# Two feed-forward tiles ahead of the last output groups, and the last blocks' sums inside the last product

## What was changed

In each local layer, w1 tiles 0 and 1 are now issued behind the last context product and ahead of the eight last output groups; tile 2, which reuses PSUM tensor 3, waits for the last output sum instead of tile 0. In the last half of layer 1, the sums of row d - 1 of blocks 2 and 3 (four matmuls) are issued behind the w2 pair of row d, and row 7's behind everything. Block 3's sums get PSUM tensor 0 and its moments the tile R2, so ScalarE makes both means before both inverse roots and VectorE runs through the rows of both blocks without the moments in between.

```diff
-    tensor_stats(k, e, "fl", 2)
-    e.wait_ge(*k.s.w2res.at(1, 1, 15))
-    tensor_stats(k, e, "fl", 3)
...
+def ln_moment(k, tag, t):
+    return k.R2[:, :] if (tag, t) == ("fl", 3) else k.RS[:, 2, :]
...
+def tensor_stats_row(k, e, tag, t, d):
+    total, squares = ln_banks(k, tag, t)
+    e.wait_ge(*k.s.lsq.at(tag, t, d))
+    sq = soft_square(k, tag, t, d) if tag == "ln1" else ln_squares(k, t)[:, d, :]
+    e.matmul(total, k.SMB[:, 0, :], hf_block(k, t, d), start=d == 0, stop=d == 7)
+    return e.matmul(squares, k.SMB[:, 0, :], sq, start=d == 0, stop=d == 7)
+
+def tensor_last_stats(k, e, d):
+    for t in (2, 3):
+        mm = tensor_stats_row(k, e, "fl", t, d)
+        if d == 7:
+            mm.then_inc(*k.s.lst.tick("fl", t))
...
     for n in (NLG, NLG + 1):
         tensor_local_context(k, e, v, l, n - 2)
-        for g in LPLAN[l][n]:
-            tensor_local_group(k, e, v, l, g)
+    for i in range(2):
+        tensor_ffn_tile(k, e, l, 0, i)
+    for g in LPLAN[l][NLG + 1]:
+        tensor_local_group(k, e, v, l, g)
...
+def tensor_ffn_tile(k, e, l, th, i):
...
+    if 60 * th + i >= 3:
+        e.wait_ge(*ffn_free(k, l, th, i))
+    elif i == 2:
+        e.wait_ge(*k.s.res.at("l", l, 3, 7))
...
 def tensor_ffn(k, e, l):
-    e.wait_ge(*k.s.res.at("l", l, 3, 7))
+
     for th in range(2):
-        for i in range(2 * NK):
+        for i in range(0 if th else 2, 2 * NK):
...
+            if (l, th, half) == (1, 1, 1) and d > 0:
+                if d == 1:
+                    e.wait_ge(*k.s.lapply.at("fl", 1, 7))
+                tensor_last_stats(k, e, d - 1)
+    if l == 1:
+        tensor_last_stats(k, e, 7)
...
-    vector_ln_block(k, e, "fl", 2)
-    vector_ln_block(k, e, "fl", 3)
+    for t in (2, 3):
+        vector_ln_var(k, e, "fl", t)
+    for t in (2, 3):
+        for d in range(0, 8, 2):
+            vector_ln_apply(k, e, "fl", t, (d, d + 1))
...
     for t in (2, 3):
         scalar_ln_mean(k, e, "fl", t)
+    for t in (2, 3):
         scalar_ln_scale(k, e, "fl", t)
```

More of the change, by code:

```diff
@@ L551, in tensor_program @@
         tensor_ffn(k, e, l)
-    tensor_stats(k, e, "fl", 2)
-    e.wait_ge(*k.s.w2res.at(1, 1, 15))
-    tensor_stats(k, e, "fl", 3)
 def ln_banks(k, tag, t):
-    i = 1 if (tag, t) in (("ln1", 0), ("fl", 3)) else 2
+    if (tag, t) == ("fl", 3):
+        return k.bank(0, 1), k.bank(1, 1)
+    i = 1 if tag == "ln1" else 2
     return k.bank(i, 0), k.bank(i, 1)
+def ln_moment(k, tag, t):
+    return k.R2[:, :] if (tag, t) == ("fl", 3) else k.RS[:, 2, :]
 def ln_before(tag, t):
@@ L596, in tensor_stats @@
 def tensor_stats(k, e, tag, t):
-    total, squares = ln_banks(k, tag, t)
     before = ln_before(tag, t)
@@ L605, in tensor_stats @@
     for d in range(8):
[L606 to L609, removed]
+        mm = tensor_stats_row(k, e, tag, t, d)
     mm.then_inc(*k.s.lst.tick(tag, t))
+def tensor_stats_row(k, e, tag, t, d):
[9 more added lines that the diff above has]
+            mm.then_inc(*k.s.lst.tick("fl", t))
 def tensor_dense(k, e):
@@ L839, in tensor_local_context @@
     mm.then_inc(*k.s.ctxd.tick("l", l, n))
+def tensor_ffn_tile(k, e, l, th, i):
+    kk, half = i // 2, i % 2
+    aw = w1_width(kk)
+    w = w1_view(k, th, kk)
+    if half == 0:
+        e.wait_ge(*ffn_loaded(k, l, 30 * th + kk))
+    if kk == 0:
+        e.wait_ge(*k.s.hf.at(("il", l), 2 * th + half, 7))
+    if 60 * th + i >= 3:
+        e.wait_ge(*ffn_free(k, l, th, i))
+    elif i == 2:
+        e.wait_ge(*k.s.res.at("l", l, 3, 7))
+    tok = 1 + 1024 * th + 512 * half
+    a, g = ffn_bank(k, th, i, 0), ffn_bank(k, th, i, 1)
+    for c in range(8):
+        rhs = k.HF[:, c, tok:tok + 512]
+        if kk == NK - 1:
+            mm = e.matmul(a[0:64 + aw], w[:, c, 0, 0:64 + aw], rhs, start=c == 0, stop=c == 7)
+        else:
+            e.matmul(a, w[:, c, 0, :], rhs, start=c == 0, stop=c == 7)
+            mm = e.matmul(g, w[:, c, 1, :], rhs, start=c == 0, stop=c == 7)
+    mm.then_inc(*k.s.w1.tick(l, th, i))
 def tensor_ffn(k, e, l):
-    e.wait_ge(*k.s.res.at("l", l, 3, 7))
     for th in range(2):
-        for i in range(2 * NK):
+        for i in range(0 if th else 2, 2 * NK):
             for block, t, at in ffn_ln(l, th):
@@ L848, in tensor_ffn @@
                     tensor_stats(k, e, block, t)
[L849 to L867, removed]
+            tensor_ffn_tile(k, e, l, th, i)
         for n in range(16):
@@ L1149, in vector_ln_var @@
     e.wait_ge(*k.s.lmu.at(tag, t))
-    e.scalar_tensor_tensor(k.RS[:, 2, :], ln_banks(k, tag, t)[1], 1.0 / DM, k.RS[:, 2, :],
+    e.scalar_tensor_tensor(ln_moment(k, tag, t), ln_banks(k, tag, t)[1], 1.0 / DM, ln_moment(k, tag, t),
                            op0=ALU.mult, op1=ALU.subtract).then_inc(*k.s.lvar.tick(tag, t))
@@ L1166, in vector_ln_apply @@
             if k.s.lsub.n >= 3 and (t, d) >= (0, 3):
-                t0, d0 = (t, d - 3) if d >= 3 else (t - 1, d + 5)
+                t0, d0 = (t, d - 3) if d >= 3 else (t - 1, (6, 7, 5)[d])
                 if ln_shared(tag, t0, d0):
@@ L1407, in scalar_ln_mean @@
         e.wait_ge(*k.s.lrs.latest())
-    if t > 0 and ln_shared(tag, t - 1, 7):
+    if t > 0 and ln_shared(tag, t - 1, 7) and (tag, t) != ("fl", 3):
         e.wait_ge(*k.s.lapply_p.at(tag, t - 1, 7))
-    e.activation(k.RS[:, 2, :], ln_banks(k, tag, t)[0], AF.Square,
+    e.activation(ln_moment(k, tag, t), ln_banks(k, tag, t)[0], AF.Square,
                  scale=1.0 / DM).then_inc(*k.s.lmu.tick(tag, t))
 def scalar_ln_scale(k, e, tag, t):
+    moment = ln_moment(k, tag, t)
     e.wait_ge(*k.s.lvar.at(tag, t))
-    e.activation(k.RS[:, 2, :], k.RS[:, 2, :], AF.Ln, bias=k.SMALL[:, 136:137]).then_inc(*k.s.ac.tick())
+    e.activation(moment, moment, AF.Ln, bias=k.SMALL[:, 136:137]).then_inc(*k.s.ac.tick())
     e.wait_ge(*k.s.ac.latest())
-    e.activation(ln_banks(k, tag, t)[1], k.RS[:, 2, :], AF.Exp,
+    e.activation(ln_banks(k, tag, t)[1], moment, AF.Exp,
                  scale=-0.5).then_inc(*k.s.lrs.tick(tag, t))
     if ln_shared(tag, t, 7):
-        e.activation(k.RS[:, 2, :], k.RS[:, 2, :], AF.Exp,
+        e.activation(moment, moment, AF.Exp,
                      scale=-0.5).then_inc(*k.s.lrs_sb.tick(tag, t))
@@ L1682, in gpsimd_ln_rows @@
         e.wait_ge(*k.s.lsub.at(tag, t, d))
-        e.tensor_tensor(dst, tmp, k.RS[:, 2, :], op=ALU.mult).then_inc(*k.s.lapply_p.tick(tag, t, d))
+        e.tensor_tensor(dst, tmp, ln_moment(k, tag, t), op=ALU.mult).then_inc(*k.s.lapply_p.tick(tag, t, d))
 def gpsimd_ffn_load(k, e, l, pos):
```

## What the kernel has to compute

```python
x = layernorm(x + causal_attention(x))            # dense: 16 heads of 64, 2048 tokens, width 1024
y = x
for l in range(2):                                # two local layers
    h = shift_token(y)                            # upper half of the features one token later
    q, k, v = split(h @ wqkv[l])                  # 8 heads of 64, q and k normalized and rotated
    y = y + local_attention(q, k, v) @ wo[l]      # windows of 512 tokens and the window before
    h = layernorm(shift_token(y)) * lg[l] + lb[l] # "il": block t is tokens 512 t to 512 t + 511
    a, g = split(h @ w1[l] + b1[l])               # 2 x 2730 wide
    y = y + (a * gelu(g)) @ w2[l] + b2[l]
x = layernorm(x + y)                              # "fl"; (v - mean) / sqrt(var + 1e-5), no scale or shift
```

## The kernel as it stood

| | before |
|---|---|
| time, median of 3 runs | 2164.04 us (2163.96 to 2164.45) |
| the profiled execution: its time / span of its slowest core | 2164.23 us / 2162.7 us (cores 2153.8 to 2162.7) |
| PE busy | 1922.3 us, 89% |
| DVE, ACT, POOL busy | 944.6, 989.3, 682.9 us |
| chain that ended last | PE 75%, DVE 9%, issue 7%, ACT 4%, DMA 3%, POOL 2% |
| first w1 matmul of layer 0 and of layer 1 | 915.52 us, 1660.40 us |
| last w2 matmul of layer 1 | 2126.6 us |

### One profiled run, no edit

How to read it: one execution, slowest core, us unless ns; L and a number is a source line. 1 busy time by engine, 2 the same in 40 slices (tenths; PEclk the granted TensorE clock), 3 DMA queues, 4 the chain that set the end, 5 groups by cost and what they waited for, 6 DMA issues and landing times.

```text
span 2162.7 us, 30845 instructions; the slowest of 8 cores (2153.8 to 2162.7 us)
## 1 busy us (share of the span) xinstructions
PE 1922.3 (89%) x10184; PEld 779.2 (36%) x10184; DVE 944.6 (44%) x1373; ACT 989.3 (46%) x1307; POOL 682.9 (32%) x765
## 2 busy tenths in 40 slices
PE   5899999988977877699999999888777999999994
PEld 3233333322322322244444444323223444444441
DVE  2555555544565677634212221245674341134213
ACT  0666666775356667463211121366674531222222
POOL 3334334331256667400000000276663011001101
PEclk9999999999978989799999999999998999999997
DMA  8141010101430110144544445310002448446942
GB/s 123 20 127 21 11 20 11 40 10 31 81 94 22 59 59 1 30 68 69 89 77 68 78 78 90 77 40 21 20 1 40 74 74 160 73 88 118 173 79 78
DMA packets 42873, 134.95 MB, mean 62 GB/s; under 512 B 5856, under 2 KB 10080, under 8 KB 40928
## 3 DMA queue, kind: packets, MB, share of 16 engines
q0 software_dynamic: 28496, 98.68, 27.3%
q1 hardware_dynamic: 14224, 34.30, 4.8%
HBM read 206.46 MB, written 16.78 MB: 103 GB/s over the span
## 4 chain that ended last, share of the span: by engine, by line
PE 75%; DVE 9%; issue 7%; ACT 4%; DMA 3%; POOL 2%; DVEq 0%; ACTq 0%; POOLq 0%
PE PS L877 14%; PE PS L865 13%; PE PS L866 13%; PE PS L728 5%; PE PS L670 4%; PE PS L771 4%; PE PS L706 3%; PE PS L790 2%; PE PS L777 2%; PE PS L676 2%; DMA HF<-xT 2%; PE PS L836 2%; PE PS L683 2%; PE PS L796 1%; DVE PS L1068 1%
## 5 line engine op out<-in xcount | busy, mean ns | idle before, releaser
L865 PE MATMUL PS<-HF,POOL 128*128 128x512 bf16 x1344 | 509.4, 379 | 2.3 <-DVE XT L1093 2.3
L866 PE MATMUL PS<-HF,POOL 128*128 128x512 bf16 x1344 | 508.7, 378 | 0.0
L1213 DVE SCALAR_TENSOR_TENSOR POOL<-PS,SMALL,POOL 128x512 bf16<-128x512 f32 (+1 forms) x176 | 132.1, 750 | 418.7 <-ACT POOL L1451 418.4
L1451 ACT ACTIVATE POOL<-PS,SMALL 128x512 f32<-128x512 f32 (+1 forms) x176 | 120.9, 687 | 400.0 <-PE PS L866 391.6
L877 PE MATMUL PS<-POOL 128*128 128x512 bf16 x1344 | 295.6, 379 | 2.6 <-DMA POOL<-w2P 2.6
L1275 ACT ACTIVATE SQT<-PS,DS 128x1024 bf16<-128x1024 f32 (+1 forms) x231 | 251.5, 1120 | 93.7 <-DVE PS L966 52.3
L1690 POOL DMA_DIRECT2D POOL<-w1P x88 | 47.0, 534 | 570.1 <-PE PS L866 517.2
L865 PEld LDWEIGHTS PS<-HF,POOL 128*128 128x128 bf16 x1344 | 130.2, 97 | 163.9 <-issue 3.7
L866 PEld LDWEIGHTS PS<-HF,POOL 128*128 128x128 bf16 x1344 | 130.9, 97 | 159.3
L877 PEld LDWEIGHTS PS<-POOL 128*128 128x128 bf16 x1344 | 129.2, 98 | 161.0 <-issue 9.4
L966 DVE TENSOR_TENSOR PS<-PS,RS 128x768 f32<-128x768 f32 (+1 forms) x120 | 130.2, 1085 | 116.5 <-PE PS L706 114.5
(11 more groups left out here) (165 smaller groups left out, 2669.7 us busy)
## 6 DMA issues: line engine op xcount, KB each, us to landing
POOL<-w1P POOLq DMA_DIRECT2D x88, 512.0 KB, 5.1
POOL<-w2P POOLq DMA_DIRECT2D x32, 704.0 KB, 6.5
XT<-xT SPq DMA_DIRECT2D x4, 2048.0 KB, 14.0
POOL<-CSH SPq DMA_DIRECT2D x16, 512.0 KB, 3.8
x1spill<-XT SPq DMA_DIRECT2D x4, 2048.0 KB, 9.1
XT<-x1spill POOLq DMA_DIRECT2D x16, 512.0 KB, 11.0
outT<-XT SPq DMA_DIRECT2D x8, 1024.0 KB, 5.7
POOL<-wqkD POOLq DMA_DIRECT2D x8, 512.0 KB, 5.3
```

What stands on the lines that cost most here:

```text
L865: e.matmul(a, w[:, c, 0, :], rhs, start=c == 0, stop=c == 7)
L866: mm = e.matmul(g, w[:, c, 1, :], rhs, start=c == 0, stop=c == 7)
L1213: e.scalar_tensor_tensor(k.MC[rows, kk, 512 * half:512 * half + 512], ffn_bank(k, th, i, 0)[0:aw], lnp(k, l, "b1a")[0:aw, kk:kk + 1], gelu ...
L1451: e.activation(gelu_slot(k, i)[0:aw], gate, AF.Gelu, bias=lnp(k, l, "b1g")[lo:lo + aw, i // 2:i // 2 + 1]).then_inc(*k.s.gelu.tick(l, th, i))
```

## Expected

The prediction took TensorE to bound the feed-forward halves. Its terms, 4.7 + 4.5 - 1.0 = 8.2 us less, gave 2155.9 us, with 2151.5 to 2159.5 in 8 cases of 10.

## Timing with the edit

About level: a run takes 0.27% less time than it did.

The changed kernel is faster: 0.9973 of the time before, 95% interval 0.9964 to 0.9982. On the 2164.04 us of before that is 2158.2 us, 5.8 us less (3.9 to 7.8); the median of all 15 runs is 2159.44 us. Each kernel has a slower state, in which the cores of one die run at a lower granted clock; five of the 15 runs after and four of the 15 before fell in it, and the ratios in this document leave such runs out. The other ten runs after took 2156.7 to 2160.1 us. The profiled execution's slowest core has a span of 2157.0 us against 2162.7 us.

A forecast was written before the change was run, and what follows sets the result against it.

The forecast's parts named there:

- 4.7 us gained by layer 0's tiles: Layer 0's feed-forward front: two tiles fill TensorE's idle 4.61 us, so tile 2 starts near 917.7 instead of 922.4.
- 4.5 us gained by layer 1's: Layer 1's feed-forward front: two tiles fill TensorE's idle 3.96 us, with tile 0 perhaps a microsecond late; 4.5 us gained.
- 1.0 us lost at the end: Tail of the kernel: 24 sums cost 5.2 us, the second block's rows give back 3.6 us; about 1 us lost.
- the clock is at 0.50 before the gap, so the first 5 us of the tiles run at 1.2 GHz: Layer 0, before the output groups: the two early tiles start at 1.2 GHz for 5 us and take 9.4 us in all.
- the clock hardly fell in the gap: Layer 1, idle gap before the output groups: TensorE's clock hardly fell there; part of the 4.5 us gain.
- tile 0 may start a microsecond late: Layer 1, early tiles: weight loads still run in the gap at 207 GB/s, so tile 0 may start a microsecond late.
- 24 of the sums delay the product's end by 5.2 us, block 2's rows start 0.5 us sooner behind it, block 3's follow 3.6 us sooner: Tail: last product ends 5.2 us later, first block's rows begin 0.5 us sooner after it, second block's gain 3.6 us.
- The strongest way to the other side: Early tiles at 1.2 GHz throughout and waiting for weights, tail costing its full 5.2 us: 2169 us; slower given 0.03.

## Afterwards

### Why the prediction was nearly right, and what was mis-sized

The forecast was 2155.9 us, 8.2 us less, from three terms: 4.7 us gained by layer 0's tiles, 4.5 us gained by layer 1's, 1.0 us lost at the end. Measured were 5.8 us less. In the mean of the eight cores the three terms came to 5.7, 3.1 and -1.0, which is 7.8 us. The time is that of the slowest core, and there they came to 5.6, under 0.1 and -1.0, which is 4.7 us; another 1.1 us came from the start of layer 1, where no term expected anything. So that the measured time lies as near to the forecast as it does is in part luck: layer 0 brought 1.0 us more than its term and the start of layer 1 1.1 us, and that hides a part of what the end of layer 1 lacked.

**The cause of the outcome.** The kernel is faster because two feed-forward tiles fill the 4.6 us in which TensorE waited for the last normalized heads of layer 0. The stretch from the last context product to the end of layer 0 is 5.7 us shorter on each of the eight cores. The tiles without the change of the end gave 0.9961 of the time before (0.9944 to 0.9977), the change of the end without the tiles 0.9999 (0.9987 to 1.0011).

**Layer 0: right, 1.0 us too small.** The step "the clock is at 0.50 before the gap, so the first 5 us of the tiles run at 1.2 GHz" held: 0.50 for 4.0 us, the pair of tiles took 8.8 us (899.42 to 908.23) instead of the 9.4 I took. What changed is not how much TensorE does but when: the output groups behind the tiles ran at full clock and took 7.80 us, where before they spent their own first 5 us at half clock (10.43 us). The slow start was moved, not added. The Trainium skill, "TensorE: Matmul & The Clock Gate", section "Part 1: The HAM clock gate", says that the throttled state is the default and that activity releases it. These rows agree: the clock stood at 0.50 through the light work ahead of the tiles (890 to 899 us) and was at 1.00 from 904 us on, behind 4 us of their matmuls.

**Layer 1: the term that was mis-sized.** The steps were "the clock hardly fell in the gap" and "tile 0 may start a microsecond late", for 4.5 us. Measured were 3.1 us in the mean of the cores and under 0.1 us on the slowest. The first step was a misreading: the 0.69 over the gap of the kernel before is the mean of a clock that was 1.00 for the first microsecond and 0.50 over the last 1.9 us, and before, the output groups of all eight cores began at half clock. So a wait of some microseconds in this place was already known to bring the clock down. The second step was short, and not the same for all cores: the first weights released tile 0 0.8 to 3.4 us behind the start of the last context product, 1.7 us in the mean, where it was 0.3 us with the loads issued earlier. On the four cores where tile 0 started 1.4 us or less behind that product, the early tiles ran at full clock and tile 2 started 16.4 to 17.1 us behind it (before: 22.0 to 22.2). On the four where it started 1.5 us or more behind it, the first matmuls ran at 1.2 GHz and tile 2 started 18.9 to 20.1 us behind it. Issuing the three loads four units earlier, the rest unchanged, removed both the wait and the fall on all eight cores (15.9 us) and brought the kernel to 0.994 of the time before (0.9925 to 0.9955).

**A second loss in layer 1 that I had not priced.** The front itself brought 4.0 us in the mean and 2.7 us on the slowest core; the rest of the shortfall is elsewhere. At the first w2 pair of layer 1's first half, TensorE waits for weights in both kernels (2.59 us before, 3.53 us after on the slowest cores). Before, the clock stayed at 1.00 on all eight cores; after, it fell on four, among them the slowest, where the next 42 matmuls took 10.91 us instead of 9.24. That is 0.9 us in the mean and 2.6 us, wait and clock together, on the slowest core. With the tiles alone the clock fell there on three cores, with the sums behind the product on two, with the change of the end alone on one, and with the earlier loads on none. So it is not shown that the early tiles bring these falls on. Why it falls there in some cases and not in others is not settled: a wait of 2.0 us went with a fall and one of 3.7 us without.

**The end: right to a tenth in sum.** The step "24 of the sums delay the product's end by 5.2 us, block 2's rows start 0.5 us sooner behind it, block 3's follow 3.6 us sooner" gave +1.0. The traces show 36.5 us behind the last w2 matmul before and 32.2 after, -4.2 against +5.2. Block 2's rows did start 0.5 us sooner; block 3's followed them after 8.1 us, 3.9 us sooner, and what came behind was 0.2 us longer. The strongest way to the other side, an end that costs its full 5.2 us because stores or casts hold block 3 back, did not come. With the sums put back behind the product the kernel was at 0.9952 of the time before (0.9937 to 0.9967): there the last w2 matmul came 5.2 us earlier, but the rest took 35.3 us, as ScalarE's second mean, which stands ahead of the first inverse root, waited for all 32 sums.

**What stays open.** From the last w2 matmul of layer 0 to the last context product of layer 1 no instruction was changed, and yet the stretch changed, both ways. Before, all eight cores took 273.4 to 273.7 us, and their clock fell to half for about 3.5 us at its start. With the early tiles it did not fall there on any core, and five cores of the kernel after took 272.4 to 272.7 us, all eight with the tiles alone 272.4 to 272.6; with the change of the end alone it fell on all eight as before. So about 1 us of the gain is the early tiles' and was in no term; why they spare the clock there is not shown. Against that, in the kernel after one core took 278.2 us and two 274.7. The traces show where it goes, and not why: counted in pieces of half a microsecond, the core at 278.2 us spent 41 us of this stretch at the lower clock, the two at 274.7 us 33.5 us each, and the other five 27 to 27.5 us. Also the instant at which the cores reach the last context product of layer 0 differs by 5 to 9 us from core to core in every trace. Both move the slowest core by as much as the terms of this forecast.

### What to carry to other kernels

Filling TensorE's gap with work that is ready brought 5.7 us in layer 0, where the gap was 4.6 us, and 6.1 us in layer 1, where it was 4.0, once the loads were early. It does so only if all that the moved work needs is ready too: move its loads ahead by as much as the work. A short wait at full clock can cost as much again in half clock (about 2 us here), so price it with both. Read a clock from short windows: a mean of 0.69 was full clock and then half. When terms are this small, reckon them for every core, as the slowest decides. Work moved from behind a product into it was paid in full here (5.19 us for 24 sums on every core), as TensorE bounds that product; move only what something behind the product waits for, and look at which in-order instruction (here the second mean) does the waiting.

### What the runs showed of the hardware that I had not expected

- Behind the lightly filled context products of layer 1 the TensorE clock fell to half in a wait for a DMA of 1.87 us (matmuls 0.63 us long instead of 0.38, for 3.2 us). In the kernel before it fell in the same place, on all eight cores, in a gap of about 4 us. By core, tiles that started 1.4 us or less behind the last context product ran at full clock. Of three that started 1.5 us behind it, two (with the tiles alone) ran at full clock and one (with the whole change) at half; the one had its last output matmul 17.6 us behind the context product, the two 15.4 us. Behind the dense w1 tiles waits of 1.9 to 3.0 us passed without a fall on all eight cores before; with early tiles in the kernel waits of 2.0 to 3.5 us there went with a fall on 9 of 32 cores, over four traces.
- Three loads of 512 KB issued together by GpSimd held the DMA share at about 1.05 and 205 to 212 GB/s. The first, issued at 1634.33, released its matmul at 1640.90, 6.6 us later, against a median of 5.1 us for all w1 loads.
